# The first batch's whole result added on VectorE ahead of the third batch's rounding, in an fp8-quantized FFN

## What was changed

All four chunks of step 0 are now added on VectorE. Chunks 0 and 1 leave BY_DMA, so their copy of x to the output and their accumulating DMA are gone, and two additions and one f32 store of 1 MB come in. The two additions stand behind the rounding of step 1 and ahead of VectorE's half of the scaling of step 2. TensorE computes chunks 0 and 1 of step 0 to the end before 2 and 3, and ScalarE evicts chunks 0 and 1 ahead of its half of the scaling of step 2.

```diff
-BY_DMA = {0: (0, 1), 1: (0, 1, 2, 3), 2: (0, 1, 2, 3), 3: (0, 1), 4: (0, 1, 2, 3), 5: (0, 1)}
-ON_DVE = ((0, 2), (0, 3), (3, 2), (3, 3), (5, 2), (5, 3), (6, 0), (6, 1), (6, 2), (6, 3), (7, 0), (7, 1), (7, 2), (7, 3))
+BY_DMA = {1: (0, 1, 2, 3), 2: (0, 1, 2, 3), 3: (0, 1), 4: (0, 1, 2, 3), 5: (0, 1)}
+ON_DVE = ((0, 0), (0, 1), (0, 2), (0, 3), (3, 2), (3, 3), (5, 2), (5, 3), (6, 0), (6, 1), (6, 2), (6, 3), (7, 0), (7, 1), (7, 2), (7, 3))
...
-                        both = {0: y[:, LAST, 2:4, :], 3: resid_low[:, :, :], 5: resid_two[:, :, :],
+                        both = {0: y[:, LAST, j - 1:j + 1, :], 3: resid_low[:, :, :], 5: resid_two[:, :, :],
...
             def second(t):
-                if t == 0:
-                    scale_y(2, 0)
                 for j in range(KC):
+                    if t == 0 and j == 2:
+                        scale_y(2, 0)
...
                     small_steps(1, 1, 1)
+                    for j in (0, 1):
+                        add_x(0, j)
                     scale_y(2, 1)
...
                 pe.wait_ge(q_ready, k + 1)
                 for j in (0, 1):
                     add_chunk(0, j, k)
-                if k < KC - 1:
-
-                    if k == 0:
-                        pe.wait_ge(y_scaled, 2 * KC)
-                    for j in (2, 3):
-                        add_chunk(0, j, k)
+
+            pe.wait_ge(y_scaled, 2 * KC)
             for j in (2, 3):
-                add_chunk(0, j, KC - 1)
+                for k in range(KC):
+                    add_chunk(0, j, k)
```

## The program it belongs to

```python
x, cond = (8, 1024, 512) f32, (8, 512) f32
# conditioning: one 512 x 512 layer per batch, from cond
ae = layernorm(cond) * ln_g + ln_b
xw = gelu(ae @ w1 + b1) @ w2 + b2
x_a, x_b = split(xw)                        # (8, 512, RANK) each, RANK = 8
layer = base_layer + einsum('bdr,bkr->bdk', x_a, x_b)
y = x + einsum('btc,bco->bto', x, layer)
# FFN with one scale for the whole tensor
scale = min(448 / max(|y|), 448)
y_fp8 = clip(y * scale, -448, 448).astype(float8_e4m3fn)     # w likewise
out = x + bf16((y_fp8 @ w_fp8.T) / (scale * w_scale) + bias)
```

## Baseline

| | us |
|---|---|
| median of 3 runs | 301.84 |
| profiled execution, its own time | 301.64 |
| its span in the trace | 299.9 |
| PE busy | 281.1 (94%) |
| DVE (VectorE) busy | 201.6 (67%) |
| ACT (ScalarE) busy | 137.7 (46%) |
| POOL (GpSimd) busy | 24.3 (8%) |

### Profiler output for the unedited kernel

How to read it: one execution, slowest core, us unless ns; L and a number is a source line. 1 busy time by engine, 2 the same in 40 slices (tenths; PEclk the granted TensorE clock), 3 DMA queues, 4 the chain that set the end, 5 groups by cost and what they waited for, 6 DMA issues and landing times.

```text
span 299.9 us, 3380 instructions
## 1 busy us (share of the span) xinstructions
PE 281.1 (94%) x1318; PEld 193.0 (64%) x1324; DVE 201.6 (67%) x197; ACT 137.7 (46%) x129; POOL 24.3 (8%) x32
## 2 busy tenths in 40 slices
PE   7999989989999999999999999999998989999960
PEld 2767444357888888888888888888884334444420
DVE  3862024188689596687387377376936999999990
ACT  3343020165325437445345345245003999999760
POOL 1270000000000000000000000000000045323000
PEclk9999999999999999999999999999999999999995
DMA  6999999993199100798940000001973039999997
GB/s 230 394 420 417 415 410 398 395 431 143 54 436 424 68 1 0 247 455 286 396 160 0 0 0 0 0 0 31 389 282 140 1 40 267 274 305 300 317 425 311
DMA packets 11627, 69.42 MB, mean 231 GB/s; under 512 B 1392, under 2 KB 1392, under 8 KB 6656
## 3 DMA queue, kind: packets, MB, share of 16 engines
q1 hardware_dynamic: 9728, 59.79, 51.4%
q0 software_dynamic: 1296, 9.44, 12.2%
q10 hardware_dynamic: 592, 0.04, 0.1%
HBM read 52.49 MB, written 26.21 MB: 262 GB/s over the span
## 4 chain that ended last, share of the span: by engine, by line
PE 83%; DVE 7%; ACT 5%; issue 2%; POOL 0%; DVEq 0%; ACTq 0%; POOLq 0%
PE ps L1142 49%; PE ps L1190 13%; PE ps L1006 5%; PE ps L1036 4%; PE ps L1026 4%; PE ps L959 3%; PE ps L1112 2%; ACT y L534 2%; PE ps L1044 1%; DVE resid_last L887 1%; DVE resid_four L887 1%; ACT scaled L569 1%; DVE y L644 1%; PE ps L1058 1%; ACT scaled L572 1%
## 5 line engine op out<-in xcount | busy, mean ns | idle before, releaser
L1142 PE MATMUL ps<-part_hi,layer_hi 128*128 128x512 f32 x216 | 84.3, 390 | 0.7 <-DVE layer_lo L703 0.7
L1142 PE MATMUL ps<-part_lo,layer_hi 128*128 128x512 f32 x216 | 84.1, 389 | 0.0
L1142 PE MATMUL ps<-part_hi,layer_lo 128*128 128x512 f32 x216 | 84.0, 389 | 0.0
L1190 PE MATMUL ps<-y_q,w_q 128*128 128x512 bf16 x243 | 54.2, 379 | 1.5 <-ACT scaled L540 0.8
L728 DVE TENSOR_REDUCE tile_max<-y (+1 forms) x28 | 33.8, 1214 | 29.0 <-ACT y L472 29.0
L1142 PEld LDWEIGHTS ps<-part_hi,layer_hi 128*128 128x128 f32 x216 | 40.6, 188 | 9.7 <-issue 1.4
L1142 PEld LDWEIGHTS ps<-part_hi,layer_lo 128*128 128x128 f32 x216 | 40.5, 188 | 8.5
L1142 PEld LDWEIGHTS ps<-part_lo,layer_hi 128*128 128x128 f32 x216 | 40.6, 188 | 8.0
L1190 PEld LDWEIGHTS ps<-y_q,w_q 128*128 128x128 bf16 x248 | 23.5, 98 | 32.2 <-issue 3.2
L462 ACT ACTIVATE part_hi<-y 128x2048 fp32r (+1 forms) x13 | 24.8, 1910 | 26.5 <-PE ps L1142 26.5
L620 DVE TENSOR_TENSOR part_lo<-y,part_hi 128x2048 fp32r<-128x2048 f32 x15 | 34.3, 2289 | 2.9 <-ACT part_hi L425 2.0
(11 more groups left out here) (146 smaller groups left out, 255.7 us busy)
## 6 DMA issues: line engine op xcount, KB each, us to landing
y<-in_x SPq DMA_DIRECT2D x6, 2048.0 KB, 11.5
y<-in_w SPq DMA_DIRECT2D x2, 4096.0 KB, 25.7
out<-y POOLq DMA_DIRECT2D x8, 1024.0 KB, 10.4
y<-in_w SPq DMA_DIRECT2D x3, 2048.0 KB, 34.0
y<-in_w SPq DMA_DIRECT2D x4, 1024.0 KB, 11.7
y<-in_x SPq DMA_DIRECT2D x3, 1024.0 KB, 14.3
out<-in_x SPq DMA_DIRECT2D x3, 1024.0 KB, 24.2
resid_four<-in_x SPq DMA_DIRECT2D x1, 2048.0 KB, 9.6
```

The costliest lines, as they stand in the source:

```text
L1142: last = pe.matmul(ps[:, first_bank + c, :], w_part, x_part[h][:, k, :], start=(k == 0 and w_part is w_hi and x_part is part_hi), stop=(k ...
L1190: last = pe.matmul(ps[:, BANKS[j] + h, :], w_q[:, k, P * j:P * (j + 1)], y_q[par][:, k, N * h:N * (h + 1)], start=(k == 0), stop=(k == KC ...
```

## Forecast, written ahead of the run

The prediction took the last stage as bound by VectorE's rounding chain and, behind it, full DMA engines. VectorE's 2.3 us delay less about 0.5 us of older traffic gave plus 1.8 us, 303.6 us, between 301.9 and 304.5.

## On the chip

The edit cost 0.56% of the run time.

The change makes the kernel slower. In the comparison it took 302.81 us (median of 20 runs, 301.97 to 305.15) against 301.53 us (20 runs, 301.0 to 302.02) before; the ratio is 1.0056, with a 95% interval of 1.0039 to 1.0072, that is plus 1.7 us. The ratio goes by the means (303.19 against 301.50 us); the medians lie 1.3 us apart. The runs of the changed kernel fall into two groups: twelve lie at 301.97 to 303.05 us (median 302.36) and eight at 303.83 to 305.15 us (median 304.35). In the upper group the mean granted clock is 0.980 to 0.987. In the lower group it is 0.992 to 0.994, but for one run at 303.05 us with 0.984. The profiled execution (304.9 us, span 303.1 us) belongs to the upper group. Its mean clock of 0.981 has two sources.

What follows compares the result with a forecast made beforehand.

Steps and rivals of the forecast that it cites:

- the forecast's reason: In the last stage, two additions of 1.14 us each lengthen VectorE's full chain, so the kernel gets 1.8 us slower.
- VectorE's chain has no idle time: In the last stage, nothing on VectorE takes up the two additions: third batch and every later addition come 2.3 us later.
- TensorE waits about 2 us, once: In the last stage, TensorE waits about 2 us a single time for the third batch, delayed on VectorE.
- about as forecast (0.5 us): At the second batch, TensorE's new order and two moved evictions win about 0.5 us, which TensorE's wait swallows.
- At most half a microsecond of older traffic ahead of the last stores: Before the change, older DMA traffic delayed the last 5.2 MB of stores by at most some 0.5 us.
- the 12.7 forecast: At the kernel's end, the last 5.2 MB of stores take 12.7 us at 2.4 us per MB.
- The saved 1.5 us of transfer turn into idle time: One adding transfer (4.1 us) becomes a plain store (2.5 us); the 1.5 us saved mostly become idle DMA time before the last stores.
- The other possibility named: Rival: total DMA work sets the end, its backlog hiding VectorE's delay; 1.5 us come off, 300.3 us; faster had chance 0.10.

## Looking back

### Why the prediction was right on the total and wrong in two terms

It was forecast that the change costs 1.8 us, 303.6 us in all, between 301.9 and 304.5. Measured were 302.81 us against 301.53 us in the median, a ratio of 1.0056 (1.0039 to 1.0072) by the means, so plus 1.7 us. The direction holds for the forecast's reason. That the size holds is luck: of two terms one was 0.8 us too small and another of 0.8 us was missing, and they cancel.

**The cause, outright.** Two more additions stand in VectorE's gapless chain and delay everything behind them by 2.3 us. At a held clock 0.9 us of that reaches the end (302.52 us with ten throwaway matmuls in TensorE's wait, 301.61 us before the change on the same chip). The other 0.8 us of the mean loss comes from the slower group of executions, 8 of 20, which took 304.35 us in the median where the others took 302.36 us. The one of them that was profiled shows TensorE's clock at 1.2 GHz for most of 3.9 us after a wait of 2.32 us for the late rounding, and with that wait filled the slower group is gone.

**VectorE's chain has no idle time: held.** The claim was 2.3 us later for the third batch and for every later addition. The store that opens the last 5.2 MB came 56.45 us after the stage's beginning before the change, and 58.71 or 58.72 us after it in every profile with both additions together and a steady clock: 2.26 us. With the two additions alone taken out it came at 56.50 us.

**TensorE waits about 2 us, once: held, but its price was missing.** The wait is 2.32 us: the second batch ended 0.6 us earlier in the stage than before, about as forecast (0.5 us), and the third began 1.7 us later. The forecast gave the wait no price of its own and said nothing of the clock behind it. In the profiled execution the clock was 1.00 in that gap and 0.57 over the 3.9 us behind it, so the third batch ended later, and VectorE's next rounding waited 0.50 us for it. The store of the sixth pair came 59.34 us into the stage, not 58.71. The evictions shifted too: the third accumulating transfer was issued at 256.82 us, against 254.62 us in an execution of the same kernel whose clock stayed up. That later traffic again met the last stores (16.16 us from there to the end, against 15.00). Together 0.63 and 1.16 us, 1.8 us, close to the 2.0 us between the groups. The way through the later transfers is read from these two traces and was not tested by itself. Of the executions of the changed kernel 8 of 20 and then 3 of 6 were of the slower group (303.83 us and more). With the gap filled by matmuls none of 31 was, in three kernels: 302.93 us was the highest of the changed kernel, 303.25 us of the one that also kept the old accumulating transfer, 302.53 us of the one with a late transfer left out. The Trainium skill, on the page "TensorE: Matmul & The Clock Gate" (Part 1: The HAM clock gate), says that a monitor of how busy TensorE has recently been passes all or half of the clock pulses, and that it runs freely, not aligned with the kernel, so that the same kernel can show different numbers of slow matmuls from run to run. The traces agree in this: the same 2.32 us of waiting left one profiled execution at 1.00 and another at 0.57.

**At most half a microsecond of older traffic ahead of the last stores: wrong, and this is the term that was mis-sized.** The claim was that VectorE's delay is shortened only by that half microsecond. It came from the end of DMA activity (298.2 us) less 12.7 us of transfer, 285.5 us, against a store ready at 283.7 us; of the 1.8 us between, 1.3 were left for the delay from issue to flow. The queues tell otherwise: from 283.8 us on they still moved 0.20 MB of accumulating and 0.47 MB of plain transfers that were not part of those stores. With one late accumulating transfer left out they moved none, and the stretch from the first of these stores to the end shrank from 16.10 to 14.51 us. So the older traffic cost 1.6 us before the change. After it, with the clock held, 14.78 us are left, 0.3 us of it. Absorbed are thus 1.3 us and not 0.5.

The two halves of the 1.6 us show where the reading went wrong. The delay from issue to flow is 0.75 us with no older traffic, and the stores then take 12.86 us, close to the 12.7 forecast; so 0.8 of the 1.6 us lie ahead of the 298.2 us. The other 0.8 lie behind it: in the kernel before a last 0.04 MB took until 299.25 us after the mean share had fallen, while without the late transfer the engines stopped together. Why less is left after the change can be read from GpSimd's issues: the first two of the eight transfers that both kernels have go out at the same time in the stage within 0.3 us, the six behind them 2.0 to 2.3 us later, so the engines have that much more time for the earlier ones. This reading was not tested by itself. The counter-test: with the same late accumulating transfer left out of both kernels the change costs 2.2 us (302.0 against 299.77 us), VectorE's delay undiminished. The Trainium skill, on "DMA: Bandwidth & Descriptors" (Issuing engines are not separate DMA queues), has DMAs of the scalar, sync and gpsimd engines run on the same 16 DMA engines and interleave. By that rule GpSimd's accumulating transfers slow SyncE's stores. The trace agrees: 0.20 MB of the one queue still moved after the first of the other's last stores had been issued, and without the late transfer the stores were done 1.6 us sooner.

**The saved 1.5 us of transfer turn into idle time: right in worth, wrong in place.** With the store changed and the additions left out the kernel took 301.51 us against 301.61 (ratio 0.9998, 0.9987 to 1.0008). With both additions done and the old accumulating transfer kept, clock held, it took 302.39 us against 302.52 with the store. Both ways the saving is nil. The idle time was expected just ahead of the last stores. It lay at the beginning of the stage: with the additions left out, the DMA share from 244 to 248 us went from 0.72 and 0.76 to 0.00, since the next results are not there yet.

**The other possibility named, that the total of DMA work alone sets the end, so that the saved 1.5 us come off in full (300.3 us): refuted as a forecast,** by the same two pairs. One half of it was true: before the change the DMA engines' older traffic held the end 1.6 us behind what VectorE's chain alone gave, and hid 1.3 of its 2.3 us of delay. And traffic that is moved out of the early gap may well count. With one of the two additions put a step later, the first pair's store was issued 6.6 us later, and the kernel took 303.83 us, 1.3 us more than at a held clock with both additions in place, at the same delay of VectorE within 0.2 us and with a profiled clock of 1.00. That the moved store is the reason is read from its trace (older traffic 0.57 MB against 0.36, and 15.92 us against 14.78 from the first of the last stores to the end) and was not tested by itself.

### What to carry to other kernels

Before a delay on one engine is added to the end, measure what stands between: count the bytes that the queues still move of older transfers when the last stores are issued, and don't infer them from a difference of two times, one of which holds a latency you don't know. Look too at whether the engines stop together: a mean share that falls is not yet the end. A DMA transfer saved where the engines have idle time beside it was worth nothing here; moved into a full stretch it went with a loss of 1.3 us. A new idle gap on TensorE can have a second price, the clock behind it, which may come in only some executions, so look at the spread and the mean clock of all runs before trusting one profile, and at the clock window by window, as a low mean can come from elsewhere in the kernel; some throwaway matmuls in the gap tell the two prices apart.

### What the runs showed of the hardware

A gap of 2.32 us without matmuls behind a busy stretch was followed by a granted clock of 0.57 over 3.9 us in one profiled execution and by 1.00 in another of the same kernel; by the times, 11 of 26 executions belonged to the slower group, and none of 31 with ten matmuls in the gap. The slower group lost 2.0 us at the end (304.35 against 302.36 us) though TensorE was not what set the pace; by the two traces 1.8 us lie in the last stage, more than half of it in the stretch of the last stores, which DMA traffic issued later had to share. Leaving out one accumulating transfer of 1 MB shortened the kernel before by 1.8 us (301.6 to 299.77), though by its queue's share (nine of them took 61.2% of 60 us) it occupies the DMA engines for 4.1 us: beyond 1.8 us the additions set the pace. With no older traffic the first bytes of a 1 MB store flowed 0.75 us after its issue. With older traffic of 0.13 MB or more on the accumulating queue at the last stores, the last bytes trailed the fall of the DMA share by about 1 us; with 0.02 MB or less by half a microsecond at most. What leaves the engines uneven was not tested.
